# Expert up-projection of a small vision tower: inputs split 128 + 64, with the 64-row parts on two row halves of the array

**Profile.** The page is one execution under the profiler, slowest core; times in us unless marked ns, Lnnn a source line. Parts: engine busy times, 40 slices in busy tenths (PEclk is TensorE's granted clock), DMA queues, the critical chain, the costliest instruction groups (busy, mean ns, idle before and its releaser), DMA issues.

```text
span 527.1 us, 14415 instructions
## 1 busy us (share of the span) xinstructions
PE 474.3 (90%) x4442; PEld 413.6 (78%) x4443; DVE 311.9 (59%) x859; ACT 177.2 (34%) x414; POOL 276.3 (52%) x525
## 2 busy tenths in 40 slices
PE   5899999988999999999999995139999999999993
PEld 3699988876777777777777774029999999999993
DVE  7899999968778787877777786951111111111111
ACT  2343333324444444444444443012222222222220
POOL 0034444467777777777777772450544445445432
PEclk9899999989999999999999998558999999999998
DMA  8945555422121212122111211313556565665650
GB/s 220 275 142 182 190 170 175 144 87 75 51 64 57 60 56 64 53 65 56 57 57 57 59 47 34 91 46 106 145 184 192 140 187 150 179 201 172 172 138 5
DMA packets 29114, 60.70 MB, mean 115 GB/s; under 512 B 4585, under 2 KB 19721, under 8 KB 29085
## 3 DMA queue, kind: packets, MB, share of 16 engines
q1 hardware_dynamic: 25354, 51.41, 32.9%
q0 software_dynamic: 3584, 8.71, 6.4%
q10 hardware_dynamic: 146, 0.22, 0.2%
HBM read 50.69 MB, written 10.37 MB: 116 GB/s over the span
## 4 chain that ended last, share of the span: by engine, by line
PE 67%; DVE 11%; issue 10%; POOL 5%; DMA 4%; SPq 1%; ACT 0%; POOLq 0%; DVEq 0%
PE pt_ps L699 11%; PE s_ps L688 8%; PE qk_ps L543 8%; PE s_ps L569 6%; PE v_ps L558 6%; PE o_ps L602 5%; PE pt_ps L580 4%; PE qk_ps L688 4%; PE v_ps L688 4%; PE o_ps L594 3%; DVE sqr L977 2%; PE t_ps L520 2%; DMA w_sb<-wtok 2%; PE t_ps L610 2%; DVE bn L1017 2%
## 5 line engine op out<-in xcount | busy, mean ns | idle before, releaser
L1216 DVE TENSOR_TENSOR yb<-pt_ps,b_sb 128x192 f32<-128x192 f32 x32 | 11.4, 358 | 128.2 <-PE pt_ps L699 128.2
L856 POOL TENSOR_TENSOR km<-qk,cst 96x294 f32<-96x294 f32 x128 | 83.7, 682 | 6.6 <-PE s_ps L569 5.9
L699 PE MATMUL pt_ps<-w_sb,hT 128*128 x384 | 68.0, 328 | 1.9 <-ACT hT L822 1.0
L699 PEld LDWEIGHTS pt_ps<-w_sb,hT 128*128 128x128 f32 x384 | 61.6, 190 | 3.2 <-issue 3.2
L863 POOL TENSOR_TENSOR pr<-ex,rden 128x294 f32<-128x294 f32 x64 | 43.3, 678 | 27.1 <-DVE rden L1000 27.1
L543 PE MATMUL qk_ps<-xp,wqkv_sb 97*96 97x98 f32 (+1 forms) x512 | 50.6, 251 | 1.9 <-ACT xp L749 1.9
L977 DVE TENSOR_REDUCE sqr<-sq 121x128 f32<-121x1024 f32 x25 | 48.5, 1942 | 0.5 <-ACT sq L733 0.5
L688 PE MATMUL s_ps<-gT,x_mem 96*128 96x128 f32 (+1 forms) x384 | 48.1, 284 | 0.5 <-ACT gT L828 0.5
L543 PEld LDWEIGHTS qk_ps<-xp,wqkv_sb 97*96 97x96 f32 (+1 forms) x512 | 46.4, 164 | 2.4 <-ACT xp L749 1.4
L688 PEld LDWEIGHTS s_ps<-gT,x_mem 96*128 96x128 f32 (+1 forms) x384 | 47.4, 199 | 0.9 <-ACT gT L828 0.9
L924 POOL DMA_INDIRECT out<-res,s_at x32 | 32.4, 1012 | 29.5 <-POOL s_at L921 29.5
(11 more groups left out here) (161 smaller groups left out, 902.3 us busy)
## 6 DMA issues: line engine op xcount, KB each, us to landing
x_mem<-w SPq DMA_DIRECT2D x32, 576.0 KB
x_mem<-xcol SPq DMA_DIRECT2D x25, 512.0 KB, 3.3
token_rows<-row SPq DMA_DIRECT2D x64, 73.5 KB
w_sb<-w SPq DMA_DIRECT2D x32, 144.0 KB, 2.2
w_sb<-wtok SPq DMA_DIRECT2D x8, 336.0 KB, 7.0
h<-token_h SPq DMA_DIRECT2D x64, 36.8 KB
token_h<-hb SPq DMA_DIRECT2D x24, 96.0 KB, 1.6
w_sb<-wtok SPq DMA_DIRECT2D x8, 96.0 KB, 5.7
```

What stands on the lines that cost most here:

```text
L699: mm = pe.matmul(out_ps[t.par][:, 0:DIM], hT[t.par][:, f, :], w2_sb[:, bass.ds(e, 1), f, :].rearrange("p e d -> p (e d)"), start=(f == 0), ...
L856: last = pool.tensor_tensor(km[:, gr, a], k, heads, ALU.mult)
```

**Old kernel.**

- time, median of 3 (range): 526.59 us (524.75 to 529.83)
- profiled execution: its own time, span: 528.96 us, 527.1 us
- granted TensorE clock, mean of the span: 0.958
- busy: PE, PEld, DVE, ACT, POOL: 90%, 78%, 59%, 34%, 52%
- busy in 440 to 460 us: PE, DVE, ACT, POOL: 20.00, 3.10, 4.94, 9.76 us of 20
- DMA in 440 to 460 us: share 0.61, 174 GB/s

**Reference program.**

```python
# h: embedded tokens + attention (left out); per expert, on layer-normed tokens xt (3136 x 192)
logits = xt @ Ws + bs
probs = softmax(logits); routes = argmax(probs); prob_max = max(probs)
h = gelu(einsum('td,edf->etf', xt, W1) + b1[:, None, :], approximate=False)   # E=8, D=192, F=768
y = einsum('etf,efd->etd', h, W2) + b2[:, None, :]
out = take_along_axis(y, routes[None, :, None], axis=0)[0] * prob_max[:, None]
return x + out
```

**Change tried.** The inputs are split 128 + 64. W1 is laid out in HBM so that the 128 partitions of a tile's buffer hold, first, rows 0 to 127 for all 768 outputs, and behind them rows 128 to 191: those for outputs 0 to 383 on partitions 0 to 63 and those for outputs 384 to 767 on partitions 64 to 127. Six products contract over 128 rows; six over 64 rows, which alternate between the two halves of the partitions and write two PSUM banks. The turned rows 128 to 191 are copied to both partition halves. The row copy moves from ScalarE (one copy of 96 x 256) to VectorE (three copies). The bias row and its load per tile are gone; the biases of all experts are loaded once, and GELU adds them, as six activations of 128 columns in place of two of 384.

```diff
--- before.py
+++ after.py
@@ -308,10 +308,10 @@
 
 
 
-        w1s = [x_mem[0:HALF + 1, 2 * i:2 * i + 2].rearrange("k a f -> k (a f)")[:, 0:2 * FFN]
-               .rearrange("k (a f) -> k a f", a=2) for i in range(2)]
+        w1s = [x_mem[:, 2 * i:2 * i + 2].rearrange("k a f -> k (a f)")[:, 0:FFN + FFN // 2] for i in range(2)]
+        b1_sb = sb("b1_sb", [128, EXPERTS * FT])
         g = [sb(f"g{i}", [128, ROW]) for i in range(4)]
-        gT = sb("gT", [HALF + 1, 2, 128])
+        gT = sb("gT", [128, 2, 128])
         hT = [sb(f"hT{i}", [128, FT, TILE]) for i in range(2)]
         yb = sb("yb", [128, DIM])
         g_at = [sb(f"g_at{i}", [128, 1], U32) for i in range(4)]
@@ -320,6 +320,7 @@
 
 
         consts_in, gb_in, wq_in, w2_in = sem("consts_in"), sem("gb_in"), sem("wq_in"), sem("w2_in")
+        b1_in = sem("b1_in")
         wt_in_sem = [sem(f"wt_in{c}") for c in range(CHUNKS)]
         h0_zero = sem("h0_zero")
         init_done = sem("init_done")
@@ -418,6 +419,7 @@
                     sp.wait_ge(c0_half_mm, 1)
                     sp.wait_ge(centred, CHUNKS)
                     sp.dma_start(b2_sb[:], b2.unsqueeze(0).to_broadcast([128, EXPERTS, DIM])).then_inc(w2_in, 16)
+                    sp.dma_start(b1_sb[:], b1).then_inc(b1_in, 16)
                 width = EXPERTS * FT * DIM // PAIRS
                 part = bass.ds(p.n * width, width)
                 sp.dma_start(w2_sb[:].rearrange("k e f d -> k (e f d)")[:, part],
@@ -456,9 +458,8 @@
 
                     at_least(sp, up_mm, 2 * (t.n - 1))
                     e = sp.value_load(eid[0:1, bass.ds(t.n, 1)], min_val=0, max_val=EXPERTS - 1)
-                    sp.dma_start(w1s[t.par][0:HALF], w1[bass.ds(e, 1)].rearrange("e k c f -> (e k) c f"))\
+                    sp.dma_start(w1s[t.par], w1[bass.ds(e, 1)].rearrange("e k f -> (e k) f"))\
                         .then_inc(w1_in[t.par], 16)
-                    sp.dma_start(w1s[t.par][HALF:HALF + 1, 0, :], b1[bass.ds(e, 1), :]).then_inc(w1_in[t.par], 16)
 
             tiles_loop(sp, tile_body)
             for i in range(2):
@@ -669,26 +670,29 @@
             def turn_rows(t):
                 pe.wait_ge(g_in[t.ring], 16 * (t.quad + 1))
                 at_least(pe, gT_done, t.n)
-                for k in range(2):
-                    mm = pe.transpose(t3_ps[0:HALF, k * 128:(k + 1) * 128],
-                                      g[t.ring][:, k * HALF:(k + 1) * HALF], ident)
-                mm.then_inc(gt_mm, 1)
+                pe.transpose(t3_ps[:, 0:128], g[t.ring][:, 0:128], ident)
+                pe.transpose(t3_ps[0:DIM - 128, 128:256], g[t.ring][:, 128:DIM], ident).then_inc(gt_mm, 1)
 
             def up(t):
                 pe.wait_ge(gT_done, t.n + 1)
                 if isinstance(t.n, int) and t.n == 1:
                     pe.wait_ge(prob_read, 1)
-                pe.wait_ge(w1_in[t.par], 32 * (t.half + 1))
+                pe.wait_ge(w1_in[t.par], 16 * (t.half + 1))
                 for hb in range(2):
                     at_least(pe, gelu_done, 2 * (t.n - 2) + 1 + hb)
                     for i in range(FH):
                         f = hb * FH + i
-                        for k in range(2):
-                            kr = HALF + 1 - k
-                            mm = pe.matmul(h_ps[t.par][hb][:, i * TILE:(i + 1) * TILE],
-                                           w1s[t.par][0:kr, k, f * 128:(f + 1) * 128], gT[0:kr, k, :],
-                                           start=(k == 0), stop=(k == 1))
-                    mm.then_inc(up_mm, 1)
+                        pe.matmul(h_ps[t.par][hb][:, i * TILE:(i + 1) * TILE], w1s[t.par][:, f * 128:(f + 1) * 128],
+                                  gT[:, 0, :], start=(i == 0), stop=False, skip_group_check=True)
+
+                for i in range(FH):
+                    for hb in range(2):
+                        r = slice(hb * 64, hb * 64 + 64)
+                        mm = pe.matmul(h_ps[t.par][hb][:, i * TILE:(i + 1) * TILE],
+                                       w1s[t.par][r, FFN + i * 128:FFN + (i + 1) * 128], gT[r, 1, :],
+                                       start=False, stop=True, skip_group_check=True)
+                        if i == FH - 1:
+                            mm.then_inc(up_mm, 1)
 
             def down(t):
                 e = pe.value_load(eid[0:1, bass.ds(t.n, 1)], min_val=0, max_val=EXPERTS - 1)
@@ -816,23 +820,22 @@
 
             def gelus(t):
                 h_ps = ((s0_ps, s1_ps), (qk_ps, v_ps))
+                e = act.value_load(eid[0:1, bass.ds(t.n, 1)], min_val=0, max_val=EXPERTS - 1)
                 at_least(act, down_mm, t.n - 1)
                 for hb in range(2):
                     act.wait_ge(up_mm, 2 * t.n + 1 + hb)
-                    act.activation(hT[t.par][:, hb * FH:(hb + 1) * FH, :].rearrange("p f t -> p (f t)"),
-                                   h_ps[t.par][hb][:, 0:FH * TILE], ACT.Gelu).then_inc(gelu_done, 1)
-
-            def copy_rows(t):
-                act.wait_ge(gt_mm, t.n + 1)
-                at_least(act, up_mm, 2 * t.n)
-                act.copy(gT[0:HALF, :, :].rearrange("k a t -> k (a t)"), t3_ps[0:HALF, 0:256]).then_inc(gT_done, 1)
+                    for i in range(FH):
+                        f = hb * FH + i
+                        ins = act.activation(hT[t.par][:, f, :], h_ps[t.par][hb][:, i * TILE:(i + 1) * TILE], ACT.Gelu,
+                                             bias=b1_sb[:, bass.ds(e * FT + f, 1)])
+                    ins.then_inc(gelu_done, 1)
 
             def tile_body(tile):
                 if t := tile(0):
                     gelus(t)
-                if t := tile(1):
-                    copy_rows(t)
-
+
+            act.wait_ge(eid_done, 1)
+            act.wait_ge(b1_in, 16)
             tiles_loop(act, tile_body)
 
 
@@ -941,7 +944,7 @@
             dve.memset(ones[:], 1.0)
             dve.memset(one1[:], 1.0)
             dve.memset(oT[0:HALF, :, :], 0.0)
-            for x in (*xp, oT, x2T, gT):
+            for x in (*xp, oT, x2T):
                 dve.memset(x[HALF:HALF + 1, :, :], 1.0)
             for x in qk:
                 dve.memset(x[:, :, PAIR_TOKENS:SPAN], 0.0)
@@ -1198,6 +1201,15 @@
             step_(dve.tensor_tensor(r_res2[:], r_res[:], vals[:, :, 3], ALU.subtract))
             step_(dve.tensor_copy(vals[:, :, 4], r_res2[:]))
             tile_values(dve, PROB, prob_ready)
+            def copy_rows(t):
+                dve.wait_ge(gt_mm, t.n + 1)
+                at_least(dve, up_mm, 2 * t.n)
+                dve.tensor_copy(gT[:, 0, :], t3_ps[:, 0:128])
+                for r in (slice(0, DIM - 128), slice(DIM - 128, 128)):
+                    last = dve.tensor_copy(gT[r, 1, :], t3_ps[0:DIM - 128, 128:256])
+                last.then_inc(gT_done, 1)
+
+            copy_rows(FIRST_BLOCK)
             dve.wait_ge(prob_placed, 1)
             dve.tensor_copy(got[:, PROB], v_ps[:, 0:3 * TILES].rearrange("p (v t) -> p v t", v=3)).then_inc(prob_read, 1)
             dve.wait_ge(prob_read, 1)
@@ -1209,6 +1221,8 @@
             dve.wait_ge(w2_in, 16 * (PAIRS + 1))
 
             def tile_body(tile):
+                if (t := tile(1)) and not is_first(t):
+                    copy_rows(t)
                 if t := tile(-1):
                     e = dve.value_load(eid[0:1, bass.ds(t.n, 1)], min_val=0, max_val=EXPERTS - 1)
                     dve.wait_ge(down_mm, t.n + 1)
@@ -1285,6 +1299,7 @@
         v = v.reshape(v.shape[:-1] + (HG, 2, DH)).swapaxes(-3, -2).reshape(v.shape)
         return np.concatenate([q[..., :HALF], k[..., :HALF], q[..., HALF:], k[..., HALF:], v], axis=-1)
 
+    w1 = a["L0_ffn_W1"]
     return {
         "consts": constants(),
         "xcol": xcol,
@@ -1297,8 +1312,8 @@
         "bproj": a["L0_attn_b_proj"],
         "wrouter": halves(a["L0_ffn_Ws"]),
         "brouter": a["L0_ffn_bs"],
-        "w1": np.ascontiguousarray(a["L0_ffn_W1"].reshape(EXPERTS, 2, HALF, FFN).transpose(0, 2, 1, 3)),
-        "b1": a["L0_ffn_b1"],
+        "w1": np.concatenate([w1[:, 0:128], np.concatenate([w1[:, 128:, 0:FFN // 2], w1[:, 128:, FFN // 2:]], axis=1)], axis=2),
+        "b1": np.ascontiguousarray(a["L0_ffn_b1"].reshape(EXPERTS * FT, 128).T),
         "w2": np.ascontiguousarray(a["L0_ffn_W2"].reshape(EXPERTS, FT, 128, DIM).transpose(2, 0, 1, 3)),
         "b2": a["L0_ffn_b2"],
     }
```

**Estimate beforehand.** TensorE was taken to bound the expert stage: 0.67 us off each 4.85 us tile, partly lost to gather waits, left near 4.6 us, about 8 to 13 us gained over 32 tiles. Forecast 515 us, 505 to 527 in 8 of 10 cases.

**Effect.** Slower: a run takes 1.1% more time than it did.

The kernel after takes 534.11 us (median; 530.13 to 535.43), the kernel before 528.65 us beside it: ratio 1.0107, 95% interval 1.0073 to 1.014. It is slower, by about 5.5 us. The profiled execution took 531.23 us and has a span of 529.4 us, 2.3 us more than the 527.1 us of the one before: 29 tiles of the expert stage take 4.0 us longer in it, while the work ahead of them ended 1.5 us earlier. The rest of the 5.5 us between the medians is not in these two traces.

What follows compares the result with a forecast made beforehand.

Steps and rivals of the forecast that it cites:

- TensorE's gain: Up projection in the expert stage: 12 instructions of 112 ns become six, 0.67 us less a tile, some 21 us in 32 tiles.
- TensorE bounds the stage: Expert stage, about 357 to 517 us: TensorE works without gaps, 4.85 us from one tile's transposes to the next's.
- row halves pair: Up projection: 64-row instructions on different row halves overlap as column halves do, so 12 of 112 ns become six.
- The gather will take part of it back: Expert-stage gather: 4.90 us before its transposes shrinks to about 3.6; a 4.4 us gather misses by 0.8 us every two tiles.
- Copies on VectorE and six GELUs beside TensorE, in idle time: Expert stage: six short GELUs, three VectorE row copies and the bias column lie in idle time; first tile loses about 0.4 us.
- The forecast way to a slower kernel: Expert stage: row halves don't overlap; mode changes and longer row copy add 0.1 to 0.2 us a tile: about 531 us; slower 0.12.

**Why the prediction was wrong.**

The measured time lies on the other side: 534.11 us beside 528.65 for the kernel before, 1.07% slower, where 515 us and faster were forecast.

**Main cause.** TensorE's own work per tile did shrink, from 4.85 to 4.53 us, but TensorE came to wait for the gather of the rows in 13 of 29 tiles, and the mean tile rose from 5.00 to 5.14 us. The gather came later because the load of W1, set off by the shorter up projection, now started 0.74 us behind it and not 1.37 us (medians). Two runs show it. With the start of the W1 load put off until the GELUs of two tiles before, and nothing else changed, the kernel took 517.01 us (ratio 0.9795 to the kernel before). With eight gather buffers in place of four it took 513.33 us (ratio 0.9713), every tile 4.53 us.

**The steps that failed.** The prediction took 0.67 us off a tile of 4.85 us for the faster up projection and put about 0.4 us back for the gather, so that a tile would take 4.6 us. Measured, the mean tile of 5.00 us lost 0.32 us of TensorE's work, gained 0.25 us of waiting for the gather (0.05 to 0.30) and 0.21 us of a register read behind these waits (0.10 to 0.31). So two terms failed: TensorE's gain, which was half as large, and the register read, which stood in the sum at nothing. Besides, the sum started at the pace of tiles that don't wait, 4.85 us, and not at the mean.

**TensorE bounds the stage, and row halves pair: right.** With eight buffers TensorE is busy 120.00 of 120 us. With the pairs undone there, the tile goes back from 4.53 to 4.85 us and the kernel from 513.33 to 525.65 us.

**The size of TensorE's gain: half of what was forecast.** The prediction took 0.67 us a tile, six instruction times of 112 ns. The trace has 0.32. The up projection takes 2.30 us, 0.29 more than the 2.01 that was reckoned with: about 0.09 us pass at the turn to half-array work, and the 12 half-array instructions take 0.87 us, not 0.67 (pairs start every 0.11 us, but the second only 0.21 us after the first). Besides, the transposes, 128 + 64 columns instead of 96 + 96, take 0.27 us, not 0.22. The Trainium skill, "TensorEngine Tiling (Array Packing)", section "Key Properties", says that a change of tiling mode drains TensorE; the delay at the change agrees with that, though no run here separates the drain from the rest.

**A term that was missing: the register read.** After each such wait the down projection started 0.96 us behind the transposes, not 0.27: TensorE reads the expert's number from SBUF just there. 13 such gaps are 8.9 us of the 17.7 us that waits cost in tiles 2 to 31 (149.0 us for 29 tiles, 131.3 us without waits). With the read moved ahead of the wait, and late gathers left, the kernel took 523.38 us (ratio 0.9905), 10.7 us less. That is about half of the 20.8 us between the kernel after and the one with eight buffers, and enough to turn the sign against the kernel before as it stands.

**"The gather will take part of it back": the right path, and a cost that came out near by luck.** The prediction had two shorter up projections cut the gather's 4.9 us to 3.6, and a gather of 4.4 us, between one of 4.03 and one of 5.33, miss by 0.8 us in every two tiles. There were 13 waits in 29 tiles, about 0.7 us each. But two errors cancelled. With half the gain the cut is 0.64 us, which leaves about 4.3 us; and the gathers that TensorE waited for came 4.3 to 5.3 us after their issue. The prediction kept the gather's time fixed while it moved everything around it. The W1 load starts at the end of the up projection, so it started 0.74 us after the gather where it had been 1.37 us (medians; 0.47 of the difference are the shorter up projection), and the gather's median landing went from 3.1 to 3.9 us. With the load 2.52 us behind the gather, it landed in 3.1 us again, and the trace names one wait for it where there were 11. The Trainium skill, "DMA: Bandwidth & Descriptors", section "Queues, rings and completion order", says that a DMA engine takes turns between its queues packet by packet; gather and W1 load are on two queues here, and the trace's later last packet, 3.83 us for 2.75, is what such sharing could give.

**Copies on VectorE and six GELUs beside TensorE, in idle time: right.** They are unchanged in the run with eight buffers, in which TensorE never waits from 380 to 500 us.

**The forecast way to a slower kernel was another one.** Row halves that don't overlap, and a longer row copy, would have given 531 us. The time came near, for other reasons: the halves overlap, and the copy is off the path.

**What to carry to other kernels.**

When an engine that bounds a stage gets faster, recompute when each transfer starts: a load that is triggered by this engine's progress moves against those that are triggered by other engines, and may land on top of one that has no slack. A ring's slack is a loop: here four tiles of 4.85 us just held result, gather and use. Four of 4.53 us held them in most tiles while gathers landed in 3.1 us (a mean of 4.65 us a tile), and not when they took 3.9 us and more. Look for transfers that arrive a few tenths of a microsecond before they are needed. Place register reads ahead of the waits that can empty an engine's queue, and price a wait with what stands behind it.

**What was not expected of the hardware.**

A register read on TensorE that added nothing between matmuls without a wait cost 0.68 us behind a wait. Half-array float32 products overlapped even where six instructions on one row half came before six on the other: 1.19 us for 12, against 0.87 us in alternating order and 1.34 us for 12 full-array ones. And a gather of 128 rows landed 0.8 us later (3.1 to 3.9 us, medians) when a load of 576 KB started 0.6 us closer behind it.
